# A fused MoE block on one core: the last four of sixteen output tiles brought to their tokens by TensorE instead of by a scatter

**Profile.** One profiled execution on the slowest core, in us unless ns is written; L12 is line 12 of the kernel. 1 busy time (PEld: TensorE's weight loads), 2 busy tenths in 40 slices (PEclk: granted clock), 3 DMA queues, 4 the chain that ended last, 5 costly groups with the idle time before them and its releaser, 6 DMA issues.

```text
span 88.7 us, 1670 instructions
## 1 busy us (share of the span) xinstructions
PE 65.9 (74%) x487; PEld 61.9 (70%) x487; DVE 31.8 (36%) x146; ACT 35.8 (40%) x108; POOL 38.8 (44%) x58
## 2 busy tenths in 40 slices
PE   2999515799759999999999999999999991000000
PEld 2899513379549999999999999999999970000000
DVE  1092398993125122223323333232222333000790
ACT  4160010500022367577576656756766630000910
POOL 5076314508778777870000754444555457400000
PEclk9999999999999999999999999999999999555555
DMA  1700000075299899999996188998851111129333
GB/s 19 262 0 0 0 0 0 4 277 216 59 321 297 279 272 379 368 340 381 397 408 272 39 253 212 292 366 299 275 205 37 33 55 37 59 66 292 119 133 104
DMA packets 6442, 16.47 MB, mean 186 GB/s; under 512 B 1056, under 2 KB 2720, under 8 KB 6432
## 3 DMA queue, kind: packets, MB, share of 16 engines
q1 hardware_dynamic: 4432, 13.21, 43.6%
q0 software_dynamic: 1024, 2.10, 6.9%
q10 hardware_dynamic: 976, 1.05, 3.7%
HBM read 14.78 MB, written 1.57 MB: 184 GB/s over the span
## 4 chain that ended last, share of the span: by engine, by line
PE 62%; DMA 12%; DVE 12%; POOL 5%; issue 3%; ACT 1%; SPq 0%; POOLq 0%; DVEq 0%
PE bank L605 24%; PE bank L597 12%; PE bank L615 11%; DMA z_sb<-z 6%; DMA xg<-in_x,idx_g 4%; PE bank L550 4%; PE bank L539 3%; DVE in_r L474 3%; DMA z<-y_sb,idx_s 3%; POOL xg L327 2%; PE bank L588 2%; PE bank L544 2%; POOL z L333 2%; PE bank L622 2%; DVE xb L528 1%
## 5 line engine op out<-in xcount | busy, mean ns | idle before, releaser
L362 ACT ACTIVATE h<-bank,par_sb 128x128 f32<-128x128 f32 x92 | 29.0, 364 | 26.3 <-PE bank L597 18.6
L605 PE MATMUL bank<-h,w_sb 128*128 128x128 f32 x184 | 25.4, 283 | 0.0
L333 POOL DMA_INDIRECT z<-y_sb,idx_s x16 | 15.5, 970 | 20.9 <-DVE y_sb L504 20.3
L605 PEld LDWEIGHTS bank<-h,w_sb 128*128 128x128 f32 x184 | 23.6, 201 | 0.0
L327 POOL DMA_INDIRECT xg<-in_x,idx_g x16 | 15.5, 967 | 7.8 <-issue 4.6
L500 DVE COPY yT<-bank 128x128 f32 x23 | 6.7, 292 | 31.4 <-PE bank L615 31.4
L597 PE MATMUL bank<-xs,w_sb 128*128 x92 | 15.7, 297 | 0.0
L615 PE MATMUL bank<-h,w_sb 128*128 128x128 f32 x92 | 14.1, 276 | 0.1
L597 PEld LDWEIGHTS bank<-xs,w_sb 128*128 128x128 f32 x92 | 13.3, 209 | 0.1
L615 PEld LDWEIGHTS bank<-h,w_sb 128*128 128x128 f32 x92 | 12.1, 192 | 0.3 <-issue 0.3
L493 DVE COPY xs<-bank 128x128 f32<-128x128 f32 x16 | 4.5, 283 | 7.1 <-PE bank L588 5.0
(11 more groups left out here) (83 smaller groups left out, 49.8 us busy)
## 6 DMA issues: line engine op xcount, KB each, us to landing
w_sb<-in_weights SPq DMA_DIRECT2D x23, 512.0 KB, 5.1
z_sb<-z SPq DMA_DIRECT2D x2, 256.0 KB, 4.5
z_sb<-z ACTq DMA_DIRECT2D x2, 256.0 KB, 4.9
x_sb<-in_x SPq DMA_DIRECT2D x1, 256.0 KB, 3.5
x_sb<-in_x ACTq DMA_DIRECT2D x1, 256.0 KB, 3.7
xg<-in_x,idx_g POOLq DMA_INDIRECT x16, 5.4
z<-y_sb,idx_s POOLq DMA_INDIRECT x16, 3.0
out<-o_sb SPq DMA_DIRECT2D x2, 128.0 KB, 1.7
```

Of the source, the lines that this page charges most:

```text
L333: nc.gpsimd.indirect_dma_start(out=z, out_offset=bass.IndirectOffsetOnAxis(ap=idx_s[:, k:k + 1].bitcast(U32), axis=0), in_=y_sb[:, k, :], ...
L362: nc.scalar.activation(out_sb[:, j % 2, m, :], z_ps(j, m), ACT.Relu, bias=columns_of(e, m)).then_inc(done, 1)
L605: last = nc.tensor.matmul(z2_ps(j, n), w2(j)[:, k, n, :], h1[:, j % 2, k, :], start=k == 0, stop=k == K - 1)
```

**Starting point.**

| what | value |
|---|---|
| median of 3 runs | 90.49 us (90.04 to 90.95) |
| profiled execution: its own time, its span | 90.44 us, 88.7 us |
| busy PE, ACT, POOL, DVE (of the span) | 74%, 40%, 44%, 36% |
| chain that ended last | PE 62%, DMA 12%, DVE 12%, POOL 5% |
| scatter: count, mean on POOL, issue to landing | 16, 970 ns, 3.0 us |
| load of a quarter of z: count, size, issue to landing | 4, 256 KB, 4.5 and 4.9 us |
| store of a quarter: size, issue to landing | 128 KB, 1.7 us |

**Computes.**

```python
def _L0_cond_ref(x, genre_embed, rms_w, wg_W, wg_b, gg_W, gg_b, W1, b1, W2, b2, W3, b3):
    var = jnp.mean(x * x, axis=-1, keepdims=True)
    xn = rms_w * (x * jax.lax.rsqrt(var + EPS))
    gate = xn @ wg_W + wg_b + (genre_embed @ gg_W + gg_b)
    gate_w = jax.nn.softmax(gate, axis=-1)
    topk_w, topk_i = jax.lax.top_k(gate_w, TOP_K)
    cw = jnp.sum(jax.nn.one_hot(topk_i, E, dtype=x.dtype) * topk_w[..., None], axis=-2)
    h1 = jax.nn.relu(jnp.einsum('bsh,ehm->bsem', x, W1) + b1)
    h2 = jax.nn.relu(jnp.einsum('bsem,emn->bsen', h1, W2) + b2)
    out_e = jnp.einsum('bsen,enh->bseh', h2, W3) + b3
    return jnp.einsum('bseh,bse->bsh', out_e, cw)
x = x + _L0_cond_ref(x, cond_256[:, None, :], ...)
```

**Modification.** Only tiles 0 to 11 are scattered. For each of the last four (LATE = 4), GpSimd gathers the combine weight of each of its 128 rows from a copy of cw in HBM, and VectorE builds a matrix late_oh with one column for each of the 1,024 tokens: it holds the row's weight where the row's token is, and zero elsewhere. TensorE multiplies it by the tile and accumulates the four tiles in two banks of PSUM, and VectorE adds these to the sum of the rest. z is cleared ahead of the scatters by a DMA from a tile of zeros (blank), since rows of the last four tiles are no longer written. Rows of z now lie by token, the two choices side by side. The diff is cut to its core.

```diff
+    LATE = 4
+    NS = NT - LATE
...
-        z_d = z.rearrange("(c p t) h -> p c t h", c=C, t=TT)
+        z_d = z.rearrange("(p t c) h -> p t c h", c=C, t=TT)
+        cw_d = cw_dram.rearrange("(p n) o -> p (n o)", p=P)
...
-            for k in range(NT):
+            for k in range(NS):
                 sp.wait_ge(z_out[k], 16)
             for q in (0, 2):
-                sp.dma_start(z_sb[:, :, quarter_tiles(q), :], z_d[:, :, quarter_tiles(q), :]).then_inc(z_in[q], 16)
...
+            nc.gpsimd.memset(blank[:, :], 0.0).then_inc(blank_set, 1)
...
             pool.wait_ge(idx_done, 2)
-            for k in range(NT):
+            pool.wait_ge(cw_out, 16)
+            for i in range(LATE):
+                nc.gpsimd.indirect_dma_start(
+                    out=cw_late[:, i:i + 1], out_offset=None, in_=cw_dram,
+                    in_offset=bass.IndirectOffsetOnAxis(ap=idx_s[:, NS + i:NS + i + 1].bitcast(U32), axis=0)) \
+                    .then_inc(cw_late_in[i], 16)
+            pool.wait_ge(z_zero, 16)
+            nc.gpsimd.iota(iota_t[:, :, :], pattern=[[1, TT], [TT, P]], base=0, channel_multiplier=0,
+                           allow_small_or_imprecise_dtypes=True).then_inc(iota_t_set, 1)
+            for k in range(NS):
                 scatter(k)
...
+            act.wait_ge(blank_set, 1)
+            act.dma_start(z.rearrange("(p n) h -> p (n h)", p=P).rearrange("p (i f) -> p i f", f=512),
+                          blank[:, :].rearrange("p (o f) -> p o f", o=1).to_broadcast([P, C * TT * H // 512, 512])) \
+                .then_inc(z_zero, 16)
             act.wait_ge(gsub_done, 1)
             nc.scalar.activation(gexp[:, :, :], gsub[:, :, :], ACT.Exp).then_inc(gexp_done, 1)
+            act.wait_ge(cw_done, 1)
+            act.dma_start(cw_d, cw[:, :, :].rearrange("p t c -> p (t c)")).then_inc(cw_out, 16)
...
             act.wait_ge(yT_done, NB)
-            for k in range(NT):
+            for k in range(NS):
                 act.wait_ge(z_out[k], 16)
             for q in (1, 3):
-                act.dma_start(z_sb[:, :, quarter_tiles(q), :], z_d[:, :, quarter_tiles(q), :]).then_inc(z_in[q], 16)
+                act.dma_start(z_sb[:, quarter_tiles(q), :, :], z_d[:, quarter_tiles(q), :, :]).then_inc(z_in[q], 16)
             for t in range(TT):
                 act.wait_ge(z_in[t // QT], 16)
-                nc.scalar.activation(s_sb[:, t, :], z_sb[:, 1, t, :], ACT.Copy, scale=cw[:, t, 1:2]).then_inc(s_done, 1)
+                nc.scalar.activation(s_sb[:, t, :], z_sb[:, t, 1, :], ACT.Copy, scale=cw[:, t, 1:2]).then_inc(s_done, 1)
             for q in (1, 3):
...
+            def one_hot(i):
+                dve.wait_ge(iota_t_set, 1)
+                dve.wait_ge(token_f_done, 1)
+                dve.wait_ge(cw_late_in[i], 16)
+                nc.vector.tensor_scalar(late_oh[:, i, :, :], iota_t[:, :, :], token_f[:, i:i + 1], cw_late[:, i:i + 1],
+                                        ALU.is_equal, ALU.mult).then_inc(late_oh_done, 1)
...
+                if 0 <= i - 14 < LATE:
+                    one_hot(i - 14)
 
             dve.wait_ge(xb_done, 2)
             dve.wait_ge(cw_done, 1)
             for q in range(QUARTERS):
                 dve.wait_ge(z_in[q], 16)
                 for t in range(q * QT, (q + 1) * QT):
-                    stepped(nc.vector.scalar_tensor_tensor(xb[:, t, :], z_sb[:, 0, t, :], cw[:, t, 0:1], xb[:, t, :],
+                    stepped(nc.vector.scalar_tensor_tensor(xb[:, t, :], z_sb[:, t, 0, :], cw[:, t, 0:1], xb[:, t, :],
                                                            ALU.mult, ALU.add))
                 after()
                 dve.wait_ge(s_done, (q + 1) * QT)
-                nc.vector.tensor_tensor(o_sb[:, quarter_tiles(q), :], xb[:, quarter_tiles(q), :], s_sb[:, quarter_tiles(q), :],
+                stepped(nc.vector.tensor_tensor(xb[:, quarter_tiles(q), :], xb[:, quarter_tiles(q), :],
+                                                s_sb[:, quarter_tiles(q), :], ALU.add))
+            after()
+            for q in range(QUARTERS):
+                dve.wait_ge(late_mm, q // 2 + 1)
+                nc.vector.tensor_tensor(o_sb[:, quarter_tiles(q), :].rearrange("p t h -> p (t h)"),
+                                        xb[:, quarter_tiles(q), :].rearrange("p t h -> p (t h)"),
+                                        bank[4 if q < 2 else 1][:, (q % 2) * QT * P:(q % 2 + 1) * QT * P],
                                         ALU.add).then_inc(o_done, 1)
 
         @block.tensor
...
+            def late(k, first, n):
+                i = k - NS
+                pe.wait_ge(y_done, k + 1)
+                pe.wait_ge(late_oh_done, i + 1)
+                if i == 0:
+                    if first == 0:
+                        pe.wait_ge(xs_done, NT)
+                    else:
+                        pe.wait_ge(h1_done, K * NB)
+                for t in range(first, first + n):
+                    last = nc.tensor.matmul(late_ps(t), late_oh[:, i, t, :], y_sb[:, k, :], start=i == 0 and t % 4 == 0,
+                                            stop=i == LATE - 1 and t % 4 == 3)
+                if i == LATE - 1:
+                    last.then_inc(late_mm, 1)
...
+                if i == NB + 2:
+                    late(NS, 0, 4)
                 if i >= E + 3:
                     turn_back(i - E - 3)
+                if i == NB + 2:
+                    late(NS, 4, 4)
+            for k in range(NS + 1, NT):
+                late(k, 0, 4)
+                late(k, 4, 4)
```

More of the change, by code:

```diff
@@ L115, in build_moe_residual @@
         y_sb = sb("y_sb", [P, NT, H])
-        z_sb = sb("z_sb", [P, C, TT, H])
+        z_sb = sb("z_sb", [P, TT, C, H])
+        blank = sb("blank", [P, 512])
+        iota_t = sb("iota_t", [P, TT, P])
+        token_f = sb("token_f", [P, LATE])
+        cw_late = sb("cw_late", [P, LATE])
+        late_oh = sb("late_oh", [P, LATE, TT, P])
         s_sb = sb("s_sb", [P, TT, H])
@@ L119, in build_moe_residual @@
         z = nc.dram_tensor("z", [C * T, H], F32, kind="Internal").ap()
+        cw_dram = nc.dram_tensor("cw_dram", [C * T, 1], F32, kind="Internal").ap()
         def columns(name):
@@ L165, in build_moe_residual, with late_ps @@
         inv_ps = bank[5][:, 0:2 * NT]
+        def late_ps(t):
+            return quarter(bank[4 if t < 4 else 1], t % 4)
         def cwT_ps(t):
@@ L210, in build_moe_residual @@
         xg_in = [sem(f"xg_in{k}") for k in range(NT)]
-        z_out = [sem(f"z_out{k}") for k in range(NT)]
+        z_out = [sem(f"z_out{k}") for k in range(NS)]
+        blank_set = sem("blank_set")
+        z_zero = sem("z_zero")
+        iota_t_set = sem("iota_t_set")
+        cw_out = sem("cw_out")
+        token_f_done = sem("token_f_done")
+        cw_late_in = [sem(f"cw_late_in{i}") for i in range(LATE)]
+        late_oh_done = sem("late_oh_done")
+        late_mm = sem("late_mm")
         xs_mm = sem("xs_mm")
@@ L266, in _ @@
                 load(j)
-            for k in range(NT):
+            for k in range(NS):
                 sp.wait_ge(z_out[k], 16)
             for q in (0, 2):
-                sp.dma_start(z_sb[:, :, quarter_tiles(q), :], z_d[:, :, quarter_tiles(q), :]).then_inc(z_in[q], 16)
+                sp.dma_start(z_sb[:, quarter_tiles(q), :, :], z_d[:, quarter_tiles(q), :, :]).then_inc(z_in[q], 16)
             for q in (0, 2):
@@ L295, in _ @@
                 for i in range(2):
-                    nc.gpsimd.iota(ids[:, :, c, i], pattern=[[1, TT]], base=c * i * T, channel_multiplier=TT,
+                    nc.gpsimd.iota(ids[:, :, c, i], pattern=[[C if i else 1, TT]], base=c * i, channel_multiplier=C * TT if i else TT,
                                    allow_small_or_imprecise_dtypes=True).then_inc(consts_set, 1)
@@ L489, in _ @@
             nc.vector.tensor_scalar(start_i[:, :], start_b[:, :], float(C * T), None, ALU.min).then_inc(start_done, 1)
+            nc.vector.tensor_copy(token_f[:, :], inv_ps[:, NS:NT]).then_inc(token_f_done, 1)
             def xs_copy(k):
```

**Predicted.** Taken as latency-bound: both branches meet near 81 us, adds end at 82.8 us, a 2.2 us store ends the span near 85.1 us; 1.7 us above span gives 86.8 us. Predicted 87.0 us, range 86.0 to 88.9 us.

**Outcome.** The kernel now needs 5.4% less time.

| | before | after |
|---|---|---|
| median | 90.27 us (89.69 to 90.95) | 85.72 us (84.81 to 86.8) |
| profiled execution: time, span | 90.44 us, 88.7 us | 85.65 us, 83.8 us |

The ratio is 0.946, with a 95% interval of 0.9374 to 0.9546. Medians take in all runs, while ratios leave out the slow ones, over 1.5% above the fastest run of the same kernel, so a ratio can differ from the quotient of two medians.

The account below looks back on a forecast made before the run.

Parts of the forecast that it names:

- The last scatter and the loads: End of the loop: last scatter, now tile 11's, 5.9 us earlier; z quarters loaded by 78.5 us, partial sums near 81 us.
- The late products: TensorE after the loop: 32 added products, 64 records, cost 7.1 us, from near 72.9 us to near 80.5 us.
- The strongest way to slower: Late products in TensorE: clock falls to its half, 64 records take 14.2 us, giving about 92.7 us; slower by over 1% 0.04.
- The side work: Clearing z, weight gathers and iota on GpSimd, one-hot builds at most 1.7 us each on VectorE: fit idle time, cost little.
- The four adds: VectorE at the end: four new adds from PSUM, 0.42 us each with small gaps, the last ending at 82.8 us.
- The start of the run: Times ahead of the tail, taken from the old trace: tile 11's scatter at 69.65 us, last yT copy near 73.4 us.

Follow-up runs that it names:

- the repeats: Kernel before and changed kernel run once more, unedited, on one chip: 89.87 us and 86.26 us, the changed kernel's ratio 0.9656.

**Why the prediction was right in direction and mechanism, and wrong in its range.**

**The main cause.** The kernel is faster because the end no longer waits for the scatters of tiles 12 to 15 before it loads z. The point to measure from is the last yT copy, in which VectorE takes the last computed block out of PSUM. The kernel before issued its loads of z 4.7 us behind that copy in two traces; the changed kernel had issued the SyncE queue's loads by then, and the ScalarE queue's went out 0.3 us behind it. With all the side work, no late products and 16 scattered tiles the kernel took 89.37 us, and with 12 scattered tiles 84.68 us: 4.7 us less, and 4.8 us less from the last yT copy to the end (14.97 and 10.19 us). Bringing the late tiles back with products and four adds cost 1.0 us by the medians and 1.6 us of that tail, 1.41 us of it on VectorE.

In all, the tail went from 15.56 to 11.83 us in the first two traces (3.7 us less) and from 15.43 to 11.12 us in the repeats (4.3 us less). The parts, -4.8 + 1.6 = -3.2 us, leave 0.5 to 1.1 us open: the kernel with the side work and 16 scatters had a tail 0.5 to 0.6 us shorter than the kernel before, and the changed kernel's own differed by 0.7 us between two traces. Why was not tried. With two late tiles the gain over the same side work was 0.9 us of span and 0.3 us by the medians.

**The last scatter and the loads: right.** The forecast had the last scatter about 5.9 us earlier and the partial sums (VectorE's sum of all but the late tiles) near 81 us. Measured from the last yT copy, the last scatter was issued 2.40 us behind it before and 3.49 us ahead of it after, 5.9 us in all. In the repeat of the changed kernel, whose start was as late as that of the trace the forecast was worked out from, the new adds began at 80.94 us. The SyncE queue's two loads went out first, and the ScalarE queue waited for the last yT copy, as was said.

**The late products: right.** They were put at 7.1 us, with an end near 80.5 us, at the same time as the partial sums. In the repeat they ended at 80.7 us and the sums stood at 80.9 us. Without the products and their adds the span fell by 1.5 us, about the 1.41 us of the adds, so TensorE's 64 records lay beside the path. The two branches are only 0.2 to 0.9 us apart, so two more late tiles, with 32 more records, would probably not be free; that was not tried.

**The strongest way to slower: did not happen.** It was that the granted clock falls to its half during the products, for 92.7 us. The clock stayed at 1.00 until they were done; they follow the loop without an idle stretch of TensorE. In the kernel without them, where TensorE had nothing to do behind the last turn back, it was 0.50 (1.2 GHz) from 75 to 79 us. This agrees with the Trainium skill, "TensorE: Matmul & The Clock Gate", Part 1, by which activity releases the throttle and idle time brings it back.

**The side work: right.** All of it together, with 16 scattered tiles, gave 0.9986 (0.993 to 1.0041). GpSimd's part ended 1.63 us before its first scatter, and each one-hot matrix took 0.81 us.

**The four adds: mis-sized.** They were put at 0.42 us each with gaps, 1.8 us in all. Each took 0.41 us, but the four together took only 1.41 us: the code puts no wait between them, and they overlap, each starting 0.33 us behind the one before. That is 0.4 us.

**The start of the run: the step that failed.** The sum took the last scatter at 69.65 us and the last yT copy near 73.4 us, fixed at the times of one trace, and that trace was one with a late start. In the first trace of the changed kernel both came 1.17 us earlier (68.48 us, and the copy at 71.97 us instead of 73.14 us). That is most of the 1.3 us by which its span, 83.8 us, lay below the 85.1 us of the sum. The gate products in TensorE, in the trace of the kernel before and then of the changed kernel (busy us, mean ns of one):

```profile
L550 PE MATMUL bank<-wgn,xT 128*128 128x8 f32 x16 | 3.5, 355 | 0.0
```

```profile
L605 PE MATMUL bank<-wgn,xT 128*128 128x8 f32 x16 | 2.0, 257 | 0.3 <-ACT xT L380 0.3
```

The same products took 3.5 us in the one and 2.0 us in the other, and VectorE could begin at 10.18 us and 9.48 us. The loop also came to its full pace sooner, near 28.8 us instead of near 31 us. The change does not cause the late start: in repeats the changed kernel began at 10.18 us and the old one at 9.46 us, and the old kernel with the layout of z alone began at 9.47 us. The Trainium skill, "TensorE: Matmul & The Clock Gate", Part 1, states that the activity window is free-running and does not reset when a kernel starts, so that the point of transition varies. The traces agree in that the point at which TensorE comes to its full pace differs; whether that is the whole cause was not tried.

**The range, and luck.** The sum gave 86.8 us, was rounded up to 87.0 us, and the range reached down to 86.0 us. The adds take off 0.4 us, and the last yT copy stood 0.5 us apart in two traces of the old kernel and 1.5 us apart in two of the changed one. The first four runs gave 85.72 us, outside the range, and the repeat 86.26 us, inside it. Of the six repeats, three recorded a mean granted clock of 0.988 to 1.00, the traced one with the late start among them, and had spans of 84.6 us; three recorded 0.865 to 0.877, with spans of 83.3 to 84.1 us. None of the first four recorded over 0.878. As far as that record tells late starts apart, the first comparison held none and the repeat held three, and which it would be was chance. The kernel before itself scattered over 88.57 to 91.21 us in the runs of these comparisons. With the late start the span came to 84.6 us, against 85.1 us by the sum.

**What to carry to other kernels.**

When the end of a kernel is a round trip through HBM that waits for the last of many writes, look at what the last few items wait for, not at bandwidth: taking four of sixteen out of the round trip was worth about 4.8 us, and work on an engine that would otherwise idle, with four adds behind it, brought them back for about 1.6 us. Compare traces from one event that lies just ahead of the change (here the last yT copy): what differs before it is not the change's. Take the run-to-run variation of the start into the range, and see it in more than one trace before you build a sum on absolute times.

**What the runs showed of the hardware.**

The granted clock of the records and TensorE's pace disagree in the traces with a late start. The windows of the first trace of the kernel before, then of the changed kernel:

```profile
8.00:28.00 20.00, 14.15 (x72) 11.22 (x73) 12.13 (x72) 2.06 (x5) 10.32 (x16) 1.00 0.35 119
```

```profile
8.00:28.00 20.00, 12.89 (x67) 10.03 (x67) 12.20 (x73) 2.54 (x7) 11.53 (x17) 0.51 0.54 179
```

From 8 to 28 us the first shows a granted clock of 1.00 and the second 0.51, near its lower level. The first eight records of layer 2, in the chains of the two:

```profile
27.95 1.71 PE bank L605 x8
```

```profile
27.36 1.64 PE bank L660 x8
```

They took 1.71 us in the one and 1.64 us in the other, where eight take 0.89 us later in both. So the pace was slow in both, whatever the record said. The mean granted clock of a run (0.925 and 0.876) is therefore no measure of its pace here, and the run with the higher one was the slower; the pace of a known group tells more. Why the record reads so was not tried.

A scatter's issue on GpSimd is longer beside a one-hot build on VectorE. The changed kernel, timeline of VectorE and GpSimd:

```profile
54.85 0.81 DVE L549 TENSOR_SCALAR late_oh<-iota_t,token_f,cw_late 128x1024 f32<-128x1024 f32 x1
```

```profile
55.21 1.29 POOL L356 DMA_INDIRECT z<-y_sb,idx_s  x1 [0.72 <-DVE y_sb L543]
...
60.90 0.97 POOL L356 DMA_INDIRECT z<-y_sb,idx_s  x1 [0.61 <-DVE y_sb L543]
```

All four issues that met a build took 1.29 us, the others 0.97 to 1.02 us. The Trainium skill, "SBUF — State Buffer", section "Who interferes with whom", says that tensor_scalar can enter a mode in which VectorE holds the port pair that it shares with GpSimd, and the other engine waits. The 0.3 us fit that: the kernel with two late tiles builds two matrices and has two issues of 1.28 to 1.29 us. Here they were hidden, as GpSimd waited for the next tile anyway.
